# Own semaphores for the first loads, and a reordered last half pass, in a hybrid layer

## The diff under test

The start-up no longer waits for any load. The first loads are seven transfers with a semaphore each (x in two halves, one for each batch; w_in in two column parts), and each engine waits for what it reads, where it first reads it. The other eleven loads are issued by SyncE in the Mamba block. The scaling of w_out by the norm's weights moves to VectorE's order in the Mamba block, behind the first batch's convolution. The second block of the start-up, which cleared the semaphores, goes.

At the end, run 4's two downs (the products with W2) move from stage 7 to stages 9 and 10, and its output to stage 10; they then stand in TensorE's order behind run 5's turned heads and output projection (the first down) and behind run 5's turn, logits and first four base products (the second). Run 5 has a bank table of its own (ALONE): four banks for the hidden products, two each for logits, ranks and downs. Its slots are issued all at once, its ranks wait for each gelu and not for all, its downs wait for one pair of sums at a time, its output tiles for one down each.

```diff
-        loads = [
-            (T.x[:, :, :], d["x"].rearrange("b (t p) m -> p (b t) m", p=P)),
...
-                for dst, src in loads:
-                    sp.dma_start(dst, src).then_inc(s_load, 16)
-                for dst, src in later_loads:
-                    sp.dma_start(dst, src).then_inc(T.s_later, 16)
-                sp.wait_ge(s_load, 16 * len(loads))
...
-                dve.wait_ge(s_load, 16 * len(loads))
-                for e in range(ET):
-                    dve.tensor_scalar(T.w_out[:, e, :], T.w_out[:, e, :], T.cols[:, C_NW + e:C_NW + e + 1], None,
-                                      ALU.mult).then_inc(s_nw, 1)
-                dve.wait_ge(s_nw, ET)
-        with nc.Block() as block:
-            @block.gpsimd
-            def _(pool):
-                for sem in (s_load, s_zero, s_const, s_nw):
-                    pool.sem_clear(sem)
+            sp.dma_start(T.x[:, 0:TPB, :], rows[:, 0:TPB, :]).then_inc(T.s_x0, 16)
+            sp.dma_start(T.w_in[:, :, DI:IN_PROJ], w_in[:, :, DI:IN_PROJ]).then_inc(T.s_win, 16)
+            sp.dma_start(T.cols[:, :], d["cols"]).then_inc(T.s_cols, 16)
+            sp.dma_start(T.rows[:, :], d["rows"].partition_broadcast(P)).then_inc(T.s_rows, 16)
+            sp.dma_start(T.w_in[:, :, 0:DI], w_in[:, :, 0:DI]).then_inc(T.s_wz, 16)
+            sp.dma_start(T.x[:, TPB:NT, :], rows[:, TPB:NT, :]).then_inc(T.s_x1, 16)
+            sp.dma_start(T.w_out[:, :, :], d["w_out"].rearrange("(k p) e -> p k e", p=P)).then_inc(T.s_wout, 16)
...
@@ def mamba, SyncE
+            for dst, src in later_loads:
+                sp.dma_start(dst, src).then_inc(T.s_later, 16)
             sp.wait_ge(T.s_later, 16 * LATER)
@@ def mamba, TensorE (the other engines likewise)
+                if b == 0:
+                    pe.wait_ge(T.s_win, 16)
...
+                if b == 0:
+                    pe.wait_ge(T.s_wz, 16)
@@ def mamba, VectorE
                 if b == 0:
+                    dve.wait_ge(T.s_x0, 16)
                     norm.vector(dve, 0)
                     norm.apply(dve, 0)
+                    dve.wait_ge(T.s_rows, 16)
+                    dve.wait_ge(T.s_cols, 16)
...
                 if b + 1 < BATCH:
+                    dve.wait_ge(T.s_wout, 16)
+                    for e in range(ET):
+                        dve.tensor_scalar(T.w_out[:, e, :], T.w_out[:, e, :], T.cols[:, C_NW + e:C_NW + e + 1], None,
+                                          ALU.mult).then_inc(s_nw, 1)
+                    dve.wait_ge(T.s_x1, 16)
                     norm.vector(dve, b + 1)
                     norm.apply(dve, b + 1)
@@ class Ffn
     def pe_base(self, pe, r, f):
-            if f % 2 == 0:
+            if f % 2 == 0 and n == 2:
     def pe_ranks(self, pe, r, s, part=range(FT)):
-        pe.wait_ge(self.s_g[1], (r + 1) * FT if r < BATCH or s else r * FT + 6)
+        if r != FINAL:
+            pe.wait_ge(self.s_g[1], (r + 1) * FT if r < BATCH or s else r * FT + 6)
     def pe_down(self, pe, r, t):
-        else:
+        elif r != FINAL:
             pe.wait_ge(self.s_mix, self.sums_until(r + 1))
...
         for f in range(FT):
+            if r == FINAL:
+                pe.wait_ge(self.s_mix, self.sums_until(r) + f // 2 + 1)
     def dve_route(self, dve, r):
-        if r >= BATCH:
+        if r >= BATCH and r != FINAL:
             dve.wait_ge(self.s_t1, r + 1)
     def dve_out(self, dve, r, t):
-        dve.wait_ge(self.s_dn, until + (t + 1 if r < BATCH else 2))
+        dve.wait_ge(self.s_dn, until + (t + 1 if len(self.bank(r, "down")) > 1 else 2))
@@
-RUNS = [WIDE, PAIR, PART, PART, PART, PART]
+ALONE = dict(turn=(6,), logits=(0, 1), index=(6,), weights=(6,), hidden=(4, 5, 2, 3), ranks=(0, 1), down=(6, 7))
+RUNS = [WIDE, PAIR, PART, PART, PART, ALONE]
-QUICK = (4, 5)
+QUICK, FINAL = 4, 5
@@ def tensor_first (run 4's second down is the old piece at o == 10, its first down that at o == 9)
-    if r in QUICK and o >= 4:
+    if r == FINAL:
+        if o == 2:
+            F.pe_turn(pe, r)
+            F.pe_logits(pe, r)
+            for f in range(4):
+                F.pe_base(pe, r, f)
+        elif o == 3:
+            F.pe_index(pe, r)
+            F.pe_base(pe, r, 4)
+            F.pe_base(pe, r, 5)
+            F.pe_weights(pe, r)
+            F.pe_base(pe, r, 6)
+            F.pe_base(pe, r, 7)
+        elif o == 4:
+            for s in range(2):
+                for f in range(FT):
+                    F.pe_slot(pe, r, f, s)
+        elif o == 5:
+            F.pe_ranks(pe, r, 0)
+            F.pe_ranks(pe, r, 1)
+        elif o == 6:
+            F.pe_down(pe, r, 0)
+            F.pe_down(pe, r, 1)
+    elif r == QUICK and o >= 4 and o < 8:
@@ def tensor_second
+    if r == FINAL:
+        return
+    if r == QUICK and 4 <= o < 8:
...
-        elif o == 7:
-            F.pe_down(pe, r, 0)
-            F.pe_down(pe, r, 1)
@@ def vector_first
+    if r == FINAL and o >= 4:
+        if o == 5:
+            F.dve_ranks_first(dve, r)
+            for j in range(4):
+                F.dve_mix_pair(dve, r, j)
+            F.dve_ranks_second(dve, r)
+        elif o == 6:
+            F.dve_out(dve, r, 0)
+            F.dve_out(dve, r, 1)
@@ def vector_second, run 4
-        elif o == 8:
+        elif o == 10:
             F.dve_out(dve, r, 0)
             F.dve_out(dve, r, 1)
```

More of the change, by code:

```diff
@@ L107, in start_up @@
 def start_up(nc, T, d):
[L109 to L113, removed]
-        loads = [
-            (T.x[:, :, :], d["x"].rearrange("b (t p) m -> p (b t) m", p=P)),
[L116 to L134, removed]
-        with nc.Block() as block:
-            @block.sync
-            def _(sp):
-                for dst, src in loads:
-                    sp.dma_start(dst, src).then_inc(s_load, 16)
-                for dst, src in later_loads:
-                    sp.dma_start(dst, src).then_inc(T.s_later, 16)
-                sp.wait_ge(s_load, 16 * len(loads))
-            @block.gpsimd
-            def _(pool):
[L147 to L182, removed]
-                dve.wait_ge(s_load, 16 * len(loads))
-                for e in range(ET):
-                    dve.tensor_scalar(T.w_out[:, e, :], T.w_out[:, e, :], T.cols[:, C_NW + e:C_NW + e + 1], None,
-                                      ALU.mult).then_inc(s_nw, 1)
-                dve.wait_ge(s_nw, ET)
-        with nc.Block() as block:
-            @block.gpsimd
-            def _(pool):
-                for sem in (s_load, s_zero, s_const, s_nw):
-                    pool.sem_clear(sem)
@@ new lines, in start_up, with _ @@
+    with nc.Block() as block:
+        @block.sync
+        def _(sp):
+            rows = d["x"].rearrange("b (t p) m -> p (b t) m", p=P)
+            w_in = d["w_in"].rearrange("(k p) e -> p k e", p=P)
+            sp.dma_start(T.x[:, 0:TPB, :], rows[:, 0:TPB, :]).then_inc(T.s_x0, 16)
[5 more added lines that the diff above has]
+            sp.dma_start(T.w_out[:, :, :], d["w_out"].rearrange("(k p) e -> p k e", p=P)).then_inc(T.s_wout, 16)
+        @block.gpsimd
+        def _(pool):
+            pool.memset(T.ident[:, :], 0.0).then_inc(T.s_zero, 1)
+            pool.memset(T.ones[:, :], 1.0).then_inc(T.s_zero, 1)
+            pool.memset(T.mask_b[:, :], 0.0).then_inc(T.s_zero, 1)
+            pool.memset(T.ident_b[:, :], 0.0).then_inc(T.s_zero, 1)
+            pool.memset(T.fall_b[:, :], 0.0).then_inc(T.s_zero, 1)
+            pool.memset(T.half[:, :], -0.5).then_inc(T.s_zero, 1)
+            pool.memset(T.minus1[:, :], -1.0).then_inc(T.s_zero, 1)
+            for e in range(DEPTH):
+                pool.memset(T.iota16[:, e:e + 1], float(e)).then_inc(T.s_zero, 1)
+            pool.wait_ge(T.s_zero, 7 + DEPTH)
+            pool.affine_select(out=T.ident[:, :], in_=T.ident[:, :], compare_op=ALU.not_equal, fill=1.0, base=0,
+                               pattern=[[-1, P]], channel_multiplier=1).then_inc(T.s_const, 1)
+            pool.affine_select(out=T.ident_b[:, :], in_=T.ident_b[:, :], compare_op=ALU.not_equal, fill=1.0, base=0,
+                               pattern=[[-1, P]], channel_multiplier=1).then_inc(T.s_const, 1)
+            pool.affine_select(out=T.fall_b[:, :], in_=T.fall_b[:, :], compare_op=ALU.not_equal, fill=-FALL, base=0,
+                               pattern=[[-1, P]], channel_multiplier=1).then_inc(T.s_const, 1)
+            pool.affine_select(out=T.upto[:, :], in_=T.ones[:, :], compare_op=ALU.is_ge, fill=0.0, base=0,
+                               pattern=[[1, P]], channel_multiplier=-1).then_inc(T.s_const, 1)
+            pool.affine_select(out=T.after[:, :], in_=T.ones[:, :], compare_op=ALU.is_gt, fill=0.0, base=0,
+                               pattern=[[-1, P]], channel_multiplier=1).then_inc(T.s_const, 1)
+            pool.affine_select(out=T.mask_b[:, :], in_=T.mask_b[:, :], compare_op=ALU.is_ge, fill=NEG, base=PRE,
+                               pattern=[[-1, DIAG]], channel_multiplier=1).then_inc(T.s_const, 1)
```

(68 more changed lines are left out.)

## What the kernel has to compute

```python
def _L0_ffn_ref(hidden_states, Wr, br, W1, b1, W2, b2, A1, B1, A2, B2):
    x = hidden_states.reshape(-1, Dm)
    probs = jax.nn.softmax(x @ Wr + br, axis=-1)
    w, idx = jax.lax.top_k(probs, K)
    combine = jnp.einsum('tk,tke->te', w, jax.nn.one_hot(idx, E, dtype=x.dtype))
    base_h1 = x @ W1 + b1
    t1 = jnp.einsum('td,erd->ter', x, A1)
    l1 = jnp.einsum('ter,efr->tef', t1, B1) * SCALING
    a = gelu_new(base_h1[:, None, :] + l1)
    ca = a * combine[:, :, None]
    mix = ca.sum(axis=1)
    t2 = jnp.einsum('tef,erf->ter', ca, A2)
    l2 = jnp.einsum('ter,edr->td', t2, B2) * SCALING
    out = mix @ W2 + combine.sum(-1, keepdims=True) * b2 + l2
...
x = x + _L0_attn_a_ref(_layernorm(x, axis=-1), ...)   # Mamba: u @ W_in, conv, scan, gate, norm, @ W_out
x = x + _L0_ffn_ref(_layernorm(x, axis=-1), ...)
x = x + _L0_attn_b_ref(_layernorm(x, axis=-1), ...)   # 16 heads, top 64 of each row of scores
x = x + _L0_ffn_ref(_layernorm(x, axis=-1), ...)
```

## Baseline

| what | before |
| --- | --- |
| time, median of 3 runs (lowest to highest) | 909.75 us (908.82 to 911.7) |
| the profiled execution's own time | 917.99 us |
| its span | 916.2 us |
| TensorE busy, share of the span | 752.8 us, 82% |
| VectorE / ScalarE / GpSimd busy | 554.5 / 445.0 / 317.1 us |
| TensorE busy from 0 to 25 us | 1.62 us |
| TensorE busy from 860 to 890 us | 22.24 of 30 us |
| granted TensorE clock, 25 to 45 us, 45 to 75 us | 1.00, 0.72 |
| granted TensorE clock, 845 to 860, 860 to 875, 875 to 890, 890 to 905 us | 1.00, 0.85, 0.69, 1.00 |
| x, 1024 KB: issue to landing | 5.2 us |
| w_in, 1288 KB: issue to landing | 9.1 us |

### Its profile

The page is one execution under the profiler, slowest core; times in us unless marked ns, Lnnn a source line. Parts: engine busy times, 40 slices in busy tenths (PEclk is TensorE's granted clock), DMA queues, the critical chain, the costliest instruction groups (busy, mean ns, idle before and its releaser), DMA issues.

```text
span 916.2 us, 13703 instructions
## 1 busy us (share of the span) xinstructions
PE 752.8 (82%) x4052; PEld 492.7 (54%) x4052; DVE 554.5 (61%) x1711; ACT 445.0 (49%) x1307; POOL 317.1 (35%) x906
## 2 busy tenths in 40 slices
PE   0867786858996899879699789988899888989788
PEld 0425533535464543456455465656566565667566
DVE  1555544554144215998877878886989977881312
ACT  0332233211401338846557566888656986545031
POOL 2131302321401035743544536455333645433011
PEclk9977888987997989989768875977887788779979
DMA  9000000000000000000000000000000000000000
GB/s 331 21 1 1 1 1 1 0 1 0 0 1 1 3 1 1 2 1 3 1 2 2 4 2 3 2 2 2 1 14 3 1 3 1 14 2 1 13 1 11
DMA packets 7112, 10.34 MB, mean 11 GB/s; under 512 B 1216, under 2 KB 5952, under 8 KB 7008
## 3 DMA queue, kind: packets, MB, share of 16 engines
q1 hardware_dynamic: 7008, 9.23, 2.9%
HBM read 8.13 MB, written 1.05 MB: 10 GB/s over the span
## 4 chain that ended last, share of the span: by engine, by line
PE 46%; DVE 15%; ACT 9%; issue 6%; DVEq 0%; POOL 0%; ACTq 0%
PE ps L875 6%; PE ps L837 6%; PE ps L857 4%; PE ps L1743 4%; ACT a_junk L1916 4%; PE ps L846 4%; PE ps L1687 3%; PE ps L1554 3%; PE ps L1763 2%; DVE a_below L2303 2%; DVE a_below L2296 2%; DVE a_y L2258 2%; DVE a_m L2301 2%; PE ps L1748 2%; PE ps L784 1%
## 5 line engine op out<-in xcount | busy, mean ns | idle before, releaser
L1916 ACT ACTIVATE a_junk<-a_y,a_thr 128x260 bf16<-128x260 f32 (+3 forms) x256 | 141.6, 566 | 0.0
L1939 ACT ACTIVATE a_prT<-ps 128x256 f32<-128x256 f32 (+3 forms) x128 | 48.7, 432 | 56.3 <-PE ps L1748 56.3
L837 PE MATMUL ps<-xnT,w 128*128 128x256 f32 (+1 forms) x192 | 67.3, 496 | 2.2 <-ACT wk L927 1.3
L846 PE MATMUL ps<-f_tm,b1l 128*128 128x256 f32 (+1 forms) x192 | 65.4, 470 | 4.1 <-ACT wq L927 2.0
L2296 DVE SCALAR_TENSOR_TENSOR a_below<-a_y,a_thr 128x260 f32<-128x260 f32 (+3 forms) x128 | 65.2, 551 | 0.5 <-DVE xn L2364 0.5
L2258 DVE TENSOR_SCALAR_CACHE_REDUCE a_y<-ps,a_little 128x260 f32<-128x260 f32 (+3 forms) x64 | 33.4, 552 | 45.7 <-PE ps L1690 38.7
L2303 DVE MATCH_REPLACE8 a_below<-a_m,a_below 128x260 f32<-128x260 f32 (+3 forms) x128 | 60.7, 485 | 0.0
L2093 POOL TENSOR_TENSOR a_place<-a_rank,a_c 128x60 f32<-128x60 f32 x32 | 11.8, 368 | 138.1 <-ACT a_junk L1916 128.0
L2351 DVE TENSOR_SCALAR a_mb<-a_y,a_thr,a_lift 128x260 bf16<-128x260 f32 (+3 forms) x128 | 51.2, 465 | 12.6 <-ACT a_flags L1924 11.6
L2305 DVE MAX8 a_m<-a_below 128x8 f32<-128x260 f32 (+3 forms) x128 | 57.0, 490 | 0.0
L2301 DVE MAX8 a_m<-a_below 128x8 f32<-128x260 f32 (+3 forms) x128 | 57.0, 488 | 0.0
(11 more groups left out here) (353 smaller groups left out, 1806.7 us busy)
## 6 DMA issues: line engine op xcount, KB each, us to landing
w2a<-in_w2a SPq DMA_DIRECT2D x1, 1536.0 KB, 13.4
w_in<-in_w_in SPq DMA_DIRECT2D x1, 1288.0 KB, 9.1
x<-in_x SPq DMA_DIRECT2D x1, 1024.0 KB, 5.2
w<-in_w SPq DMA_DIRECT2D x1, 1024.0 KB, 11.9
out<-x SPq DMA_DIRECT2D x8, 128.0 KB, 1.8
w_out<-in_w_out SPq DMA_DIRECT2D x1, 512.0 KB, 10.1
b1l<-in_b1l SPq DMA_DIRECT2D x1, 512.0 KB, 12.5
wq<-in_wq SPq DMA_DIRECT2D x1, 512.0 KB, 8.9
```

What stands on the lines that cost most here:

```text
L837: pe.matmul(self.hidden_bank(r, f), T.w1[:, k, f * P:(f + 1) * P], xT[:, k, :], stop=False, start=(k == 0 and (r < BATCH or f % 2 == 0)), ...
L846: pe.matmul(self.hidden_bank(r, f), T.b1l[:, f * P:(f + 1) * P], self.tm[:, s, self.cols(r)], start=False, stop=True, skip_group_check=Tru ...
L1916: act.activation(junk[:, u % 2, 0:width(g)], y[:, g % YR, u, 0:width(g)], ACT.Sign, bias=bias(u), scale=-1.0, accum_out=out[:, g % 2, u:u ...
```

## Timing with the edit

New time over old: 0.9715, so faster.

The changed kernel takes 888.69 us (median of 4 runs, 883.27 to 891.35), against 910.73 us for the kernel before in the runs beside it (4 runs, 908.82 to 918.91). The ratio is 0.9715, with a 95% interval of 0.967 to 0.9759.

A forecast was written before the change was run, and what follows sets the result against it. The prediction held that at both ends of the kernel one engine waits for another; 13 us from the start plus 8 us from the end made 21 us, so 889 us was predicted, range 882 to 897.

The forecast's parts named there:

- 13 us at the start: Start-up: first projection 14 us earlier, less the 1.14 us scaling of w_out moved into VectorE's path, leaves 13 us gained.
- 8 us at the end: From 852.0 us on: moved downs and more banks gain 8 us of about 13 us idle, despite a new routing gap.
- the block's end at 5.3 us: Start-up block: with seven load issues of about half a microsecond each, it should end near 5.3 us.
- the projection at 12.3: TensorE's first projection: a 6.7 us chain from the statistics puts it near 12.3 us instead of 26.46.
- its dates for x and the projection: Start: the first half of x, 512 KB, there by 6 us, and the first projection near 12.3 us.
- The scaling of w_out cost what was predicted: Mamba block: moving this scaling into VectorE's path was to cost 1.14 us of the start's gain.
- The failing step: End: TensorE waits from 852.0 us for the third half pass's sums, and the moved downs fill that wait.
- The forecast removal of hand-overs to the gelu: End, last half: more banks remove hand-overs between matmuls and gelu; part of the 8 us, not sized separately.
- about 13 us counted as idle: End: the idle time from which the prediction counted 8 us as gained.
- the gap that was forecast at 2.5 us: End: VectorE's routing of the last half, now behind the second down, makes a new gap of some 2.5 us.
- The sum: Whole kernel: 13 us at the start plus 8 us at the end make 21 us, giving about 889 us.
- The feared slowdown: Loads starve the Mamba stage's instruction fetches, the last routing waits for both downs, the clock falls: 914 us; slower, chance 0.02.

The follow-up runs named there:

- run 4: Not a follow-up run: the kernel's third half pass, whose sums are done at 837.54 us in the changed kernel, against 855.47 us before.

## Review

### Why the prediction was right, and where its end was not

The prediction of 889 us was two terms: 13 us at the start and 8 us at the end. The measured kernel takes 888.69 us against 910.73. That the forecast lies 0.3 us from the median is luck: the changed kernel's own four runs spread over 8 us.

**The main cause, by the traces, is the start.** It gives 14.3 us at the first x that the Mamba block stores (69.84 against 84.18 us), the end 10.3 us. VectorE's first statistics began at 19.73 us, because the start-up block could end only after SyncE had issued all sixteen loads; in the changed kernel they begin at 5.20 us, and the first projection at 11.92 instead of 26.46 us, 14.5 us earlier. The new start with the old end took 901.87 us against 911.5 (ratio 0.9875, 0.982 to 0.993); the new end without the start's gain took 900.65 (0.9895, 0.9815 to 0.9975). So the medians alone, 9.6 and 10.9 us, do not rank the two; the stretches of the traces do. The prediction had the block's end at 5.3 us and the projection at 12.3; both came within 0.4 us.

**Both halves of the start's change are needed, and they do not add.** With the semaphores but with all loads issued in the start-up block, the statistics began at 20.35 us, later than in the kernel before: SyncE's last issue, at 18.59 for 1.32 us, held the block. With the issues moved but one wait for all seven first loads, they began at 13.54 us, when w_out had landed, and the projection at 20.27, 6.2 of the 14.5 us. The kernel before waited for both at once: its first loads were in and w_out was scaled at 14.1 us, and its issues ended only at 18.7, so the issues hid the landings. The prediction named the issues as what held the block; that the landings behind them are worth 8.35 us of the 14.5 was in its dates for x and the projection, but not said.

**The scaling of w_out cost what was predicted.** It takes 1.13 us in VectorE's order, and at the last of VectorE's short operations behind it the lead is 58.94 - 45.45 = 13.5 us, against 14.5 before it. At the first stored x it is 14.3 us again: TensorE's work between the two was 0.84 us shorter, at a granted clock of 0.70 instead of 0.61 of full speed. That is not shown to come from the change: with the same start and the old end the clock there was 0.61, as before, and the lead stayed at 13.7 us. The wait of GpSimd for the last load, until 26.81 us, cost nothing, since the second norm's variance is ready only at 37.98.

**The end: right in direction, wrong in its parts.** The failing step is that TensorE waits from 852.0 us for the sums of the third half pass (run 4) and that the moved downs fill that wait, with the end's 8 us counted from idle time alone. From those sums to the last output the kernel before took 58.5 us and the changed one 48.2, 10.3 us less. The forecast removal of hand-overs to the gelu is seen: in the kernel before, the chain that ended last goes through ScalarE's gelus at 887.70 and 894.94 us, 0.85 us each, and in the changed kernel it goes through none behind the routing. Three things differ from the prediction:

- There was no such wait to fill. The 2.53 us of the chain from 851.99 in the kernel before are VectorE's idle time; TensorE was busy in all of them with the third half pass's ranks. It idled only 1.07 us ahead of its downs, so of about 13 us counted as idle there were about 11 (10.1 from the sums on and 0.9 just ahead). And this place did not get shorter (1.33 us in the changed kernel): the moved downs need the sums as well, and the heads that now come first wait for VectorE's scaling of the last attention group, which stands behind the same sums (the sums end at 837.54, the scaling starts at 837.55). What the first down does fill is the last norm, where TensorE had idled 3.38 us.
- The moved downs are the smaller part. With them put back and the last half's own banks and order kept, the stretch took 50.8 us. So banks and order are worth 7.7 us, the moved downs 2.6 us on top of them. The routing behind the second down makes the gap that was forecast at 2.5 us; it measures 1.92 us, and it takes back part of what the moved downs bring.
- Nearly half of the 10.3 us is not idle time. TensorE's idle time fell by 5.8 us, and 4.5 us came off its busy time for the same 204 matmul records, as the granted clock of the stretch went from 0.88 to 0.96. The sum had no term for that.

The end's term, without the granted clock, was too small (8 for 10.3 us), and so was the start's (13 for 14.3 us, and for 13.7 with the same start and the old end). Measured, the two make 24.6 us in the traces, against 22.0 us between the medians and 22 to 30 us by the interval of the ratio. The total was met because the terms were near, not because each part was understood.

**The feared slowdown did not come.** It was to come from loads that starve the Mamba stage, and from a last routing that waits while the clock falls. From the first statistics to the first convolution it took 14.85 us with the DMA engines busy for 0.99 of that time (5.20 to 20.05) and 14.86 us in the kernel before, with 0.34 (19.73 to 34.59), so no slowing by the loads is seen there. And the last routing did wait for both downs, but TensorE idled for 1.92 us only; the clock fell behind this gap, but over the whole stretch it rose from 0.88 to 0.96.

### What to carry to other kernels

A block that starts transfers ends when the issuing engine has issued the last of them: with all loads issued in it the last issue ended at 19.9 us, and the first engine behind the block began at 20.35. To gain from waiting for each load where it is read, move the issue of what is not needed yet behind the block's end too: here either half alone gave 6.2 us or nothing, both together 14.5.

When the last piece of work has the chip to itself, give it the memory banks that the finished work leaves, and put ready matmuls where another engine is about to hold TensorE up. Price the new order by the granted clock too: here, with fewer gaps, the same 204 matmul records took 43.94 us instead of 48.45, at a clock of 0.96 instead of 0.88. Before an idle entry of the chain that ended last is counted as one engine's wait, look up which engine was idle: here it was VectorE, with TensorE busy throughout.

### What the runs showed of the hardware

Around the last routing the granted clock follows the gaps. In the kernel before, TensorE was busy 3.31 of the 8 us from 863.6 on, around the norm; the clock then stood at 0.50 and 0.52, the lower of its two levels (1.2 of 2.4 GHz), although TensorE was busy 4.28 of the 4.30 us from 880.20 on, and came back to 1.00 behind it:

```profile
863.60:871.60 8.00, 3.31 (x17) 2.05 (x14) 3.47 (x10) 1.18 (x2) 0.73 (x1) 0.94 0.10 33
871.60:880.20 8.60, 5.62 (x20) 4.16 (x20) 2.63 (x15) 1.50 (x6) 0.00 (x0) 0.50 0.00 0
880.20:884.50 4.30, 4.28 (x11) 3.45 (x12) 0.95 (x3) 1.27 (x1) 0.00 (x0) 0.52 0.02 4
884.50:914.00 29.50, 27.25 (x123) 22.55 (x121) 4.67 (x9) 6.72 (x16) 5.00 (x4) 1.00 0.00 0
```

In the changed kernel TensorE ran almost without a gap through the corresponding work (9.36 of 9.40 us), and the clock fell only behind the routing's gap of 1.9 us, to 0.78 over 7.9 us:

```profile
846.30:855.70 9.40, 9.36 (x46) 8.03 (x46) 0.00 (x0) 0.39 (x1) 0.00 (x0) 1.00 0.00 0
855.70:863.60 7.90, 6.00 (x25) 5.21 (x26) 4.36 (x19) 2.37 (x4) 0.00 (x0) 0.78 0.11 35
```

The price is seen in one group: the eight logit matmuls took 1.88 us at the lower level and 1.06 us in the changed kernel. The Trainium skill, "TensorE: Matmul & The Clock Gate", in the section "What's actually happening" of Part 1, says that the throttled state is the default and activity releases it. These rows agree: the clock came back to 1.00 behind a stretch in which TensorE was busy 4.28 of 4.30 us. Which of the gaps set each fall was not tried.

The middle of the kernel, which no variant changed, took between 761.4 and 773.6 us from the first stored x to the third half pass's sums over six profiled executions, at mean granted clocks of 0.85 and 0.83. Why the clock differs there was not tried. The spread is more than the 10.3 us of the whole end. This is why the end's parts are read from stretches of the traces, which repeat to 0.01 us in three kernels with the same end (48.18 to 48.19 us), and not from the medians.
